# A transformer block on one core: the value projection ahead of the scores, two layer-1 tiles ahead of the last output projection, and one wait less on GpSimd

## The diff under test

Three places. GpSimd adds `b2` to the residual without waiting for `b_9` (counted when VectorE has finished the scales of the first layer's bias). TensorE projects the values directly after the keys, before the first two score tiles, and ScalarE copies them out directly after the keys, before the first exponential. In the body whose scores are the last batch's, TensorE computes layer-1 tiles 4 and 5 before the first half of the output projection instead of after it.

```diff
 def residual_2(f):                      # gpsimd
                 pool.wait_ge(S["hn_made"], 2 * f + 2)
-                pool.wait_ge(S["b_9"], f + 1)
                 tt(x1_of(f), x1_of(f), b2_bc[:].unsqueeze(1).broadcast_to([P, TT, D]),
                    ALU.add, "x1b_made")
...
                 if a is not None and a > 1:
                     project_k(a)
+                    project_v(a)
                 for g in range(G + 1):
                     if c is not None and g < G:
                         scores_2(c, 2 * g, masked)
                         scores_2(c, 2 * g + 1, masked)
-                    if g == 0 and a is not None and a > 1:
-                        project_v(a)
...
-                    project_out(c, 0, None)
                     layer_1(f, 4, None)
                     layer_1(f, 5, None)
+                    project_out(c, 0, None)
                     project_out(c, 1, None)
...
                 if a is not None and a > 1:
                     keys(a)
+                    values_in(a)
                 if c is not None:
                     for n in range(16):
                         exps(c, n)
-                        if n == 2 and a is not None and a > 1:
-                            values_in(a)
```

## What the kernel has to compute

```python
# x, ctx: (8, 256, 512) f32; 32 heads of 16, keys and values in 8 groups
x = x + attention(layernorm(x), ctx, causal_mask, padding_mask)   # q, k, v, softmax, Wo
x = x + ffn(layernorm(x))

def ffn(x):
    h = silu(bitlinear158(x, w1, b1))            # 512 -> 2048, quantised
    h = gelu(h, approximate=False)
    h = layer_norm(h, ln_g, ln_b)
    return bitlinear158(h, w2, b2)               # 2048 -> 512, quantised
```

## Baseline

| | before |
|---|---|
| time, median of 3 runs | 578.07 us (577.45 to 578.16) |
| profiled execution, its time / its span | 578.07 us / 576.1 us |
| mean granted TensorE clock | 0.961 |
| TensorE (PE) busy | 520.6 us, 90% |
| VectorE (DVE) busy | 490.2 us, 85% |
| ScalarE (ACT) busy | 351.4 us, 61% |
| GpSimd (POOL) busy | 144.0 us, 25% |
| chain that ended last | PE 52%, DVE 25%, issue 9%, DMA 6%, ACT 3%, POOL 3% |

### Profiler output for the unedited kernel

One profiled execution on the slowest core, in us unless ns is written; L12 is line 12 of the kernel. 1 busy time (PEld: TensorE's weight loads), 2 busy tenths in 40 slices (PEclk: granted clock), 3 DMA queues, 4 the chain that ended last, 5 costly groups with the idle time before them and its releaser, 6 DMA issues.

```text
span 576.1 us, 9034 instructions
## 1 busy us (share of the span) xinstructions
PE 520.6 (90%) x3425; PEld 287.9 (50%) x3425; DVE 490.2 (85%) x730; ACT 351.4 (61%) x424; POOL 144.0 (25%) x106
## 2 busy tenths in 40 slices
PE   4978888999899999999999999999869999798696
PEld 3855325654475456545663566455424553243343
DVE  4689928879999888998999889988896889959995
ACT  2234480568658764885659573967368557868840
POOL 5103031301710442016200611041104104234120
PEclk9986797999989999999999999999979999999999
DMA  6888594898115822464237502571126311200002
GB/s 199 279 205 327 160 283 107 318 330 219 44 44 181 196 50 80 135 191 101 73 117 180 120 18 99 172 162 40 43 59 149 73 44 39 48 9 1 36 2 75
DMA packets 32994, 72.17 MB, mean 125 GB/s; under 512 B 7167, under 2 KB 14529, under 8 KB 29950
## 3 DMA queue, kind: packets, MB, share of 16 engines
q1 hardware_dynamic: 31286, 67.13, 40.0%
q0 software_dynamic: 576, 4.19, 1.8%
q10 hardware_dynamic: 1088, 0.24, 0.2%
HBM read 46.50 MB, written 20.61 MB: 116 GB/s over the span
## 4 chain that ended last, share of the span: by engine, by line
PE 52%; DVE 25%; issue 9%; DMA 6%; ACT 3%; POOL 3%; SPq 1%; DVEq 0%; ACTq 0%; POOLq 0%
PE FF L892 8%; PE FF L944 6%; PE S L774 6%; DVE negm L1419 6%; PE PV L831 4%; PE PV L814 4%; PE S L798 4%; PE FF L711 3%; ACT PT L1138 3%; PE PV L774 2%; DVE work L1568 2%; POOL st L510 2%; PE FF L894 2%; PE FF L906 2%; DMA K<-neg_d 2%
## 5 line engine op out<-in xcount | busy, mean ns | idle before, releaser
L1138 ACT ACTIVATE PT<-S 128x1024 f32<-128x1024 f32 x128 | 124.5, 1034 | 23.3 <-PE S L798 23.1
L1419 DVE TENSOR_REDUCE negm<-S 128x4 f32<-128x1024 f32 x88 | 105.6, 1214 | 20.2 <-PE S L774 18.7
L798 PE MATMUL S<-Q,K 100*128 100x512 bf16 x256 | 73.5, 394 | 14.0 <-ACT PT L1138 8.3
L814 PE MATMUL PV<-PT,vaug 128*32 128x256 f32 x1024 | 70.2, 393 | 0.6 <-ACT PT L1138 0.6
L892 PE MATMUL FF<-w1t,xqT 128*128 128x512 bf16 x256 | 65.8, 379 | 5.0 <-ACT wq_sb L1172 3.4
L774 PE MATMUL S<-K,Q 97*128 97x256 bf16 x352 | 57.0, 290 | 5.6 <-DVE negm L1419 3.0
L831 PE MATMUL PV<-wo_sb,num 128*128 128x512 f32 x128 | 58.5, 601 | 1.2 <-POOL num L510 1.2
L1172 ACT ACTIVATE work<-FF,s 128x512 f32<-128x512 f32 x48 | 33.0, 687 | 36.3 <-PE FF L894 36.3
L1419 DVE TENSOR_REDUCE negm<-PV 128x4 f32<-128x1024 f32 x40 | 48.8, 1220 | 6.5 <-PE PV L774 5.9
L711 PE MATMUL FF<-xnT,wq_sb 128*128 128x256 f32 x224 | 51.0, 383 | 0.0
L1196 ACT ACTIVATE work<-work 128x2048 bf16<-128x2048 f32 x12 | 22.9, 1910 | 44.3 <-DVE work L1574 44.0
(11 more groups left out here) (231 smaller groups left out, 912.2 us busy)
## 6 DMA issues: line engine op xcount, KB each, us to landing
Q<-q_d SPq DMA_DIRECT2D x15, 768.0 KB
q_d<-part SPq DMA_DIRECT2D x8, 768.0 KB, 3.6
x_sb<-in_x SPq DMA_DIRECT2D x8, 512.0 KB, 4.1
ctx_sb<-in_ctxT SPq DMA_DIRECT2D x8, 512.0 KB, 5.1
work<-in_w SPq DMA_DIRECT2D x4, 1024.0 KB, 13.3
q_d<-part SPq DMA_DIRECT2D x8, 512.0 KB, 3.3
xb_sb<-in_x SPq DMA_DIRECT2D x8, 512.0 KB, 4.2
work<-in_w POOLq DMA_DIRECT2D x4, 1024.0 KB, 9.5
```

Of the source, the lines that this page charges most:

```text
L798: last = pe.matmul(where, K[0:ROWS_2, g, kt * P:(kt + 1) * P], Q[0:ROWS_2, g, 2 * pair:2 * pair + 2, :], start=not masked, stop=True)
L814: last = pe.matmul(PV[32 * r:32 * r + 32, g % 4, :], vaug[:, c % 2, kt, g, :], PT[:, n % PT_SLOTS, r, :], start=(kt == 0), stop=(kt == TT ...
L1138: act.activation(PT[:, n % PT_SLOTS, :, :], ST[n % 2][:], ACT.Exp, scale=0.25).then_inc(S["pt_made"], 1)
L1419: dve.tensor_reduce(negm[:, t, R * g:R * g + R], RING_1[n % 3][:], AX.X, ALU.max, negate=True).then_inc(S["max_made"], 1)
```

## Measured

Slower: a run takes 1.2% more time than it did.

The changed kernel took 583.9 us (median of 4 runs, 582.84 to 586.53) against 577.76 us (median of 4 runs, 576.53 to 578.16): the ratio is 1.0116, with a 95% interval of 1.0078 to 1.0155, so it is slower by about 6.7 us (0.0116 x 577.76). The direction was forecast, the size was not: 581.0 us, and at most 583.2 us. The medians themselves are 6.1 us apart.

The account below looks back on a forecast made before the run. The prediction took each softmax stage as bound by 16 exponentials in a row on ScalarE, TensorE nearly full beside it. 3.3 + 0.5 + 0.3 - 1.2 = 2.9 us, from 578.07 to 581.0 us, range 578.2 to 583.2 us.

Parts of the forecast that it names:

- The full bodies: Softmax start in the bodies from 177, 238 and 299 us: net about 1.1 us lost in each, 3.3 us in all.
- the 0.71 us gap: ScalarE's idle time before the third score tile's exponentials, in the body from 239 us; forecast to go.
- the 0.37 us copy: ScalarE's copy of the values inside the run of exponentials; forecast to be mostly hidden.
- The rival: Softmax stage: later start absorbed within the 16 exponentials, end's 1.2 us and some relief remain, 576.6 us; chance of faster 0.11.
- The first body: First of the six changed bodies: transfers follow its softmax stage, so only 0.5 us lost was counted.
- The body from 361 us: VectorE already held TensorE back there; with the addition running earlier, only 0.3 us lost was counted.
- the forecast relief: Body from 361 us: VectorE's 4.59 us scaling beside GpSimd's addition, which runs earlier without the wait; only 0.3 us loss counted.
- The sixth body: TensorE waited 5.51 us for ScalarE after its first tiles, so the value projection is free: 0.
- The tail: Last scores body: two layer-1 tiles fill the 1.21 us wait for GpSimd's division; all from the second projection 1.2 us earlier.

## Review

### Why the direction was right and the size too small

The main cause, with its number: the value projection stands ahead of the scores, so the first exponential starts 4.22 us after the key projection and not 2.43 us, and each full body (from 177, 238 and 299 us) pays 1.2 us. With this part alone the kernel took 582.56 us against 577.16 us, 0.87% (0.61 to 1.13%) of the 1.16% lost. With only TensorE's order changed and ScalarE's copy left in its place it took 582.32 us (0.85%), so the copy is not the reason. The second cause is the removed wait of GpSimd. In the changed kernel it costs 1.02 us in the body from 361 us, which went from 63.61 to 62.59 us when the wait was put back. What the first body and the sixth lost beyond 0.96 and 0.26 us, the share of the value projection, goes with stretches in which TensorE's granted clock was 0.50, and whether the change makes these longer is not shown.

**The full bodies: right.** The prediction argued that 1.8 us of delay would come back only in part, as the 0.71 us gap and most of the 0.37 us copy, and that 0.3 us more would be lost behind the first tiles, 1.1 us a body. The three bodies took 1.17, 1.19 and 1.20 us more. The rival, that the later start would be absorbed within the 16 exponentials, didn't happen: ScalarE had about 1 us to give back, and gave it.

**The first body: too small.** It counted 0.5 us because transfers follow; it was 1.83 us. 0.96 us had been lost by the first layer-1 matmul (22.69 us after the key projection against 21.73 us), so the transfers hid less than was counted on. Another 0.89 us lies in the eight matmuls of the next output projection, 5.11 us against 4.22 us, which ran partly at a granted clock of 0.50 in both kernels; the same eight take 3.43 us in the next body, at full clock. Over the eight traces these took 3.57 to 5.11 us: 4.91 to 5.11 us in the three with both the projection and the copy early, and 3.57 us with only TensorE's order changed, where 0.65 us came back and the stretch lost 0.31 us in all. Whether the long ones belong to the change was not tested.

**The body from 361 us: this step failed.** The prediction said that "without the removed wait that addition runs earlier, and I count only 0.3 us", as if an earlier addition could only relieve. 0.3 us is indeed what the value projection alone costs there (62.58 against 62.27 us). The changed kernel lost 1.34 us. What was left out is what an earlier addition meets on VectorE, and the rest of GpSimd's queue: removing one wait released the next addition as well, which then ran as soon as its input had landed, and that one fell on the short chain that makes the bias scales. With the wait removed alone, a cast of four elements took 2.25 us and not 0.17, TensorE waited 2.08 us, and four score matmuls ran at half clock (1.91 us and not 1.04): 2.75 us more in this body, and 0.76% (0.45 to 1.06%) in the kernel. With the wait kept for the second addition only, the cast took 0.17 us again, and the body 62.66 us and not 65.02. The first addition has a small cost of its own: it stretched an operation on two elements from 0.16 to 0.54 us, and the body was 0.39 us longer than the 62.27 us of before. So the forecast relief was outweighed even there.

The Trainium skill (SBUF — State Buffer, "Who interferes with whom") says that VectorE and GpSimd share one port pair as an exclusive lock held for a whole instruction, that casts, tensor-scalar operations and operations with two inputs in SBUF can need it, and that reductions on this chip never do. The traces agree: the cast took 2.25 us and a two-input operation on two elements 2.20 us beside an addition, and ended with it, while a reduction beside the other addition took its usual 1.22 us.

**The two costs don't add.** Alone they cost 0.87% and 0.76%, together 1.16%. The intervals are too wide to tell this from a plain sum, but the traces show it in the body from 361 us: the removed wait cost 2.75 us there alone and 1.02 us beside the value projection. With the value projection first TensorE comes to the bias scales 1.2 us later, so the same late scales hold it for 0.86 us and not 2.08 us, and its granted clock stayed at 1.00.

**The sixth body: 0 was predicted, 1.07 us measured.** The prediction took the value projection as free there, because TensorE waited 5.51 us for ScalarE anyway. Alone it cost 0.26 us: the wait did hide the matmuls, but ScalarE's copy now stands ahead of the first exponential, and TensorE's next score tiles came 0.28 us later. The rest goes with the clock. After that long wait TensorE worked for a while at a granted clock of 0.50, and with either order of the values the body was longer the longer that lasted (the first four rows have them in their old place):

| kernel | work at 0.50, us | sixth body, us |
|---|---|---|
| before | 3.6 | 61.68 |
| tiles first alone | 3.7 | 61.73 |
| wait removed alone | 4.2 | 61.93 |
| wait moved behind the first addition | 6.5 | 62.66 |
| values first on TensorE, copy late | 5.8 | 62.30 |
| values first alone | 3.6 | 61.94 |
| changed, wait put back | 3.8 | 62.00 |
| changed | 6.1 | 62.75 |

In the changed kernel TensorE worked at 0.50 for 6.1 us (from 429.09 to 435.2 us), where the value projection alone left 3.6 us. That VectorE then waited 0.73 us for TensorE's transposes says that the late bias scales were not what held this body up. Whether the removed wait lengthens the half clock or chance does isn't settled.

**The tail: 1.2 us less was predicted, 1.10 us less measured, and that agreement is luck.** Two layer-1 tiles were moved ahead of the last output projection, into its wait for the division on GpSimd, to bring all behind its second half forward by 1.2 us. Alone this took 1.48 us out of that stretch of the trace, and 1.46 us in the changed kernel with GpSimd's wait put back (46.87 us against 48.33 us), but alone the timed ratio was 0.9997 (0.9965 to 1.0029). In the changed kernel the same stretch even grew by 0.30 us (522.13 - 473.50 = 48.63 us), since the matmuls ahead of the projection ran at half clock. Two traces without the swap, at half clock in the same place, have 48.39 and 48.77 us there: nothing was gained. The whole tail was 1.10 us shorter all the same, because later on the second layer's first 32 matmuls took 8.55 us before, partly at half clock, and 7.08 us changed.

**The range.** It ended at 583.2 us. From the first changed place to the end the traces give 1.83 + 1.17 + 1.19 + 1.20 + 1.34 + 1.07 - 1.10 = 6.7 us where the prediction had 2.9 us. The 3.8 us between them are 1.33 in the first body, 1.04 in the body from 361 us, 1.07 in the sixth, 0.26 in the three full ones and 0.10 in the tail. Only the second of these is a step with its sign wrong; the first was mis-sized, and in the first and the sixth the clock has a large part: 0.89 us in the eight matmuls of the first, and all but 0.26 us of the sixth goes with it.

### What to carry to other kernels

Work that fills an engine's wait looks like an interruption where it stands: before moving it forward, count what the consumer's first item loses (1.8 us here) against the gaps that it can give back (1.0 us). When a wait is taken from an engine with a queue, follow every instruction behind it, not only the one that waited; here most of the harm came from the second. Keep short operations of a critical chain apart from a long operation on GpSimd: here those that were held up, a cast and operations with two inputs, lost whatever was left of the long one (2.1 us in one place, 0.38 us in another), while reciprocals and reductions kept their 0.17 and 1.22 us.

### What the runs showed of the hardware

Costs of a stall go beyond the stall. A wait of 2.08 us on TensorE was followed by a granted clock of 0.50 (1.2 GHz and not 2.4 GHz) for 3.4 us, and the body lost 2.75 us. Waits of nearly the same length were followed by different low stretches in different executions: 5.51 us of waiting by 3.6 us of work at 0.50, 5.36 us by 6.5 us of it. In the last scores body a wait of 3.36 us was followed by 0.50 in the changed kernel and by 1.00 in the kernel before.

Of two operations on VectorE and GpSimd, the one that began first kept its length and the other paid. The first of two scalings took its usual 1.28 us; the addition that began during it took 3.27 us for 2.35 (the same addition at 200.51 us of the kernel before); and the second scaling, begun during the addition, took 3.39 us for 1.28. When the addition had begun first, it kept its 2.34 us and the small operation paid it all.
